# Sparse multi-head attention: the matmuls behind the softmax shifts, regrouped by row groups and banks

**Profile.** How to read it: one execution, slowest core, us unless ns; L and a number is a source line. 1 busy time by engine, 2 the same in 40 slices (tenths; PEclk the granted TensorE clock), 3 DMA queues, 4 the chain that set the end, 5 groups by cost and what they waited for, 6 DMA issues and landing times. The chain is left out here.

```text
span 2776.8 us, 44515 instructions; the slowest of 8 cores (2767.1 to 2776.8 us)
## 1 busy us (share of the span) xinstructions
PE 2468.5 (89%) x17455; PEld 1048.7 (38%) x17455; DVE 1796.6 (65%) x3754; ACT 1237.5 (45%) x1726; POOL 314.6 (11%) x335
## 2 busy tenths in 40 slices
PE   2998799999999887999999997889999997679799
PEld 0654223322236442322222444323322224334598
DVE  7367777777724686777776156877777742664764
ACT  0244356656643442656566335436656660202122
POOL 1241100000003310000000033100000000014100
PEclk9556799999985587999999756989999998779999
DMA  2000000000000000000000000000000002100132
GB/s 74 1 1 1 16 13 14 8 10 10 6 1 1 1 10 11 13 10 12 10 9 3 1 1 1 13 11 14 10 9 10 10 1 64 43 1 1 43 99 62
DMA packets 51122, 43.48 MB, mean 16 GB/s; under 512 B 19703, under 2 KB 45562, under 8 KB 50362
## 3 DMA queue, kind: packets, MB, share of 16 engines
q1 hardware_dynamic: 48898, 39.01, 5.3%
q10 hardware_dynamic: 2016, 1.64, 0.2%
HBM read 26.06 MB, written 0.29 MB: 9 GB/s over the span
## 5 line engine op out<-in xcount | busy, mean ns | idle before, releaser
L672 ACT ACTIVATE step_room<-ps,factors 128x768 f32<-128x768 f32 (+2 forms) x876 | 770.8, 882 | 629.2 <-PE ps L961 625.3
L1469 DVE TENSOR_REDUCE max_parts<-ps 128x1 f32<-128x512 f32 (+3 forms) x1488 | 850.8, 606 | 294.0 <-PE ps L922 285.3
L978 PE MATMUL ps<-step_room,V 128*32 128x384 f32 (+4 forms) x3504 | 722.4, 491 | 12.7 <-ACT step_room L672 7.4
L982 PE MATMUL ps<-step_room,ones 128*32 128x384 f32 (+4 forms) x3504 | 722.4, 491 | 0.0
L922 PE MATMUL ps<-K,kv_big 96*128 96x512 f16 (+3 forms) x1488 | 543.1, 372 | 46.6 <-DVE max_parts L1469 20.2
L961 PE MATMUL ps<-kv_big,K 98*128 98x384 f16 (+2 forms) x1752 | 425.5, 324 | 11.3 <-DMA kv_big<-shift 11.3
L922 PEld LDWEIGHTS ps<-K,kv_big 96*128 96x128 f16 (+2 forms) x1488 | 145.7, 100 | 570.5 <-DVE max_parts L1469 455.0
L978 PEld LDWEIGHTS ps<-step_room,V 128*32 128x32 f32 (+3 forms) x3504 | 127.0, 108 | 285.1 <-issue 205.3
L961 PEld LDWEIGHTS ps<-kv_big,K 98*128 98x128 f16 (+2 forms) x1752 | 164.5, 103 | 183.5 <-issue 99.8
L1458 DVE TENSOR_SCALAR step_room<-places,place 72x128 f16<-72x128 f16 (+12 forms) x624 | 201.7, 379 | 25.5 <-PE ps L901 23.2
L576 POOL TENSOR_TENSOR O<-O,sums 128x384 f32<-128x384 f32 (+2 forms) x54 | 48.4, 896 | 1465.2 <-DVE sums L1500 1465.2
(11 more groups left out here) (283 smaller groups left out, 2559.4 us busy)
## 6 DMA issues: line engine op xcount, KB each, us to landing
kv_big<-q_high SPq DMA_DIRECT2D x288, 24.0 KB, 1.8
filt<-in_phi SPq DMA_DIRECT2D x64, 108.0 KB, 2.6
m_in<-in_m_plus SPq DMA_DIRECT2D x16, 256.0 KB, 3.0
m_in<-in_m_minus SPq DMA_DIRECT2D x16, 256.0 KB, 3.4
kv_big<-q_low SPq DMA_DIRECT2D x144, 24.0 KB, 1.8
x<-in_x SPq DMA_DIRECT2D x2, 1152.0 KB, 10.8
up_w<-in_up SPq DMA_DIRECT2D x1, 2304.0 KB
kv_big<-q_high SPq DMA_DIRECT2D x96, 18.0 KB, 1.8
```

What stands on the lines that cost most here:

```text
L672: act.activation(probs[0:rows, slot, :, 0:s.QC], ps[0:rows, 2 * slot:2 * slot + 2, 0:s.QC], ACT.Exp, scale=factors[0:rows, 2:3]).then_inc( ...
L978: pe.matmul(ps[DH * j:DH * (j + 1), 4 + pair, 0:s.QC], V[s.index][0:rows, b, kt, hd * DH:(hd + 1) * DH], probs[0:rows, slot, j, 0:s.QC], s ...
L982: mm = pe.matmul(ps[64 + DH * j:64 + DH * (j + 1), 4 + pair, 0:s.QC], ones[0:rows, 0:DH], probs[0:rows, slot, j, 0:s.QC], start=kt == 0, s ...
L1469: free(dve.tensor_reduce(max_parts[0:s.P, place_, hd * s.QT + qt, k:k + 1], bank()[0:s.P, 0:size], AX, ALU.max))
```

**Starting point.**

| | us |
|---|---|
| runs of the kernel | 2777.02, 2779.39, 2878.88 (median 2779.39) |
| span of the profiled execution (slowest core) | 2776.8 |
| spans of the eight cores | 2767.1 to 2776.8 |

**Computes.**

```python
def psa(f, qw, qb, kw, kb, vw, vb, ow, ob):
    B, N, C = f.shape
    d = C // NUM_HEADS
    k = int(N * SPARSE_RATIO)
    Q = (f @ qw + qb).reshape(B, N, NUM_HEADS, d).transpose(0, 2, 1, 3)
    K = (f @ kw + kb).reshape(B, N, NUM_HEADS, d).transpose(0, 2, 1, 3)
    V = (f @ vw + vb).reshape(B, N, NUM_HEADS, d).transpose(0, 2, 1, 3)
    scores = jnp.einsum('bhnd,bhmd->bhnm', Q, K) / jnp.sqrt(jnp.float32(d))
    _, idx = jax.lax.top_k(scores.mean(axis=2), k)
    sV = jnp.take_along_axis(V, idx[..., None], axis=2)
    ss = jnp.take_along_axis(scores, idx[:, :, None, :], axis=3)
    aw = jax.nn.softmax(ss, axis=-1)
    o = jnp.einsum('bhnk,bhkd->bhnd', aw, sV)
    return o.transpose(0, 2, 1, 3).reshape(B, N, C) @ ow + ob
```

**Change tried.** The maxima matmuls read only the high f16 parts: 32 rows of the array instead of 96. The kept keys get a further copy, `K_heads`, in which head hd lies on partitions 32 hd to 32 hd + 31, as it does in `q_high`. The two heads of a pair are issued one behind the other, in two row groups and into the two work banks, after one wait until all earlier work in these banks has been reduced. The agenda counts pairs, and VectorE reduces two banks for each entry. The wait for the query stack moves from the maxima to the first scores of a round.

```diff
 def max_items(r):
-    return sum(PARTS[n][0].QT * len(PARTS[n][0].key_blocks) * HEADS for n in ROUND_PARTS[r])
+    return sum(PARTS[n][0].QT * len(PARTS[n][0].key_blocks) * HEADS // 2 for n in ROUND_PARTS[r])
...
             K = [sl(f"K{s.side}", [128, B, HEADS, s.KW], F16) for s in SCALES]
+            K_heads = [sl(f"K_heads{s.side}", [128, B, s.KW], F16) for s in SCALES]
...
+                    act.activation(K_heads[s.index][DH * hd:DH * hd + DH, b, :], K[s.index][0:DH, b, hd, :], ACT.Copy)
                     act.activation(K[s.index][DH:2 * DH, b, hd, :], K[s.index][0:DH, b, hd, :], ACT.Copy
                                    ).then_inc(copies_made, 1)
...
+            def await_queries(r):
+
+                pe.wait_ge(q_stack_in[r % Q_RING], q_loads[r % Q_RING].step(16 * QUERY_DMAS * len(ROUND_PARTS[r])))
+
             def maxima(r):
 
-                pe.wait_ge(q_stack_in[r % Q_RING], q_loads[r % Q_RING].step(16 * QUERY_DMAS * len(ROUND_PARTS[r])))
                 for n in ROUND_PARTS[r]:
-                    s, b = PARTS[n][0:2]
+                    s, b, c = PARTS[n][0:3]
+                    at = token(s, b, c)
                     for qt in range(s.QT):
                         for k0, size in s.key_blocks:
-                            for hd in range(HEADS):
-                                full(pe.matmul(bank()[0:s.P, 0:size],
-                                               queries(n)[0:3 * DH, hd, qt * s.P:(qt + 1) * s.P],
-                                               K[s.index][0:3 * DH, b, hd, k0:k0 + size], start=True, stop=True))
+                            for pair in range(2):
+
+                                pe.wait_ge(work_free, work.at)
+                                for hd in (2 * pair, 2 * pair + 1):
+                                    rows = slice(DH * hd, DH * hd + DH)
+                                    full(pe.matmul(ps[0:s.P, 6 + work.at % 2, 0:size],
+                                                   q_high[rows, at + qt * s.P:at + (qt + 1) * s.P],
+                                                   K_heads[s.index][rows, b, k0:k0 + size], start=True, stop=True))
                                 yield
...
                     if (pair, kt) == (0, 0):
 
+                        if m in ROUND_STEP:
+                            await_queries(PARTS[n][3])
                         pe.wait_ge(shift_in[0 if PARTS[n][4] else 1], 32 * (shifts_before(li, n) + 1))
...
                             for hd in range(HEADS):
                                 free(dve.tensor_reduce(max_parts[0:s.P, place_, hd * s.QT + qt, k:k + 1],
                                                        bank()[0:s.P, 0:size], AX, ALU.max))
-                                yield
+                                if hd % 2:
+                                    yield
```

**Forecast.** It took TensorE to set the attention stage's pace, then to wait serially on VectorE's reductions of both banks. Terms +60, +25, +15, +5 and -10 made +95 us, less a little for placement: 2868 us, 8 in 10 between 2815 and 2925.

**Effect.** Run time went up by 5.5%.

The changed kernel takes 2933 us where the kernel before takes 2778: a ratio of 1.055, 95% interval 1.0501 to 1.0598. It is slower.

A forecast was written before the change was run, and what follows sets the result against it.

The forecast's parts named there:

- a serial cycle of 1.75 us per pair: Attention stage, maxima pairs: 0.42 us to the first reduction, 1.29 for two reductions, then the release, about 1.75 us.
- best case for TensorE alone: Attention step with both row groups together: 1.65 - 0.46 + 0.23, plus some 0.1 for tiling, or 1.5 us.
- whether the matmuls overlap hardly matters: Maxima pair: the cycle contains only the first matmul's latency, so overlap of the two hardly changes it; no size given.
- 54 pairs in the layers' first rounds, +25 us: First round of each layer, where nothing else fills TensorE: 54 pairs at 1.75 instead of 1.29 us, +25 us.
- pairs beside the steps +60 us: Attention steps: some 400 pairs 512 wide, each 0.1 to 0.2 us later, +60 us.
- outputs between pairs +15 us: VectorE's outputs and divisions between two pairs now stall TensorE directly, +15 us.
- the later wait for the queries gives back 10 us: Query load, now awaited after the first maxima: -10 us.
- the key copy costs 5: The extra ScalarE copy per gather: +5 us.
- every term was priced at the upper clock: The whole sum, together +95 us: none of its terms mentions the granted clock.
- The strongest way to the other side: Some 400 steps: VectorE's cycle hidden, 0.15 us saved per step, about 2720 us; faster by over 2% given 0.07.

**Why the sign was right and the size wrong.**

**What happened.** The kernel became 5.5% slower (interval 5.0 to 6.0%), mainly because TensorE now waits until VectorE has reduced both work banks before it starts the next pair of maxima matmuls. With each matmul waiting for its own bank only, all else as changed, the kernel took 2857 us instead of 2933, so 76 of the 155 us went. With that wait alone put into the kernel before, with 96-row matmuls and no row groups, it took 4.65% more than before (3.9 to 5.4%). The two parts can be set side by side on core 1: four kernels take 2770 us (before), 2889 (the wait alone), 2854 (32-row matmuls in row groups, each waiting for its own bank) and 2928 (both, the change). So the wait costs 119 us alone and 74 on top of the 32-row matmuls, and these cost 84 us alone and 38 on top of the wait. A large part of what the 32-row matmuls cost is the clock: with them TensorE is longer at its lower clock, and the weighting and score matmuls, unchanged, took 64 us more busy time.

**Step: a serial cycle of 1.75 us per pair.** Right. The prediction added up 0.42 us from matmul to first reduction, 1.29 us for two reductions, and a release. The step after the change is 1.77 us against 1.65 before, and it is the same 1.77 us where the pair is two 96-row matmuls one after the other. With the reductions halved the step fell to 1.53 us and the whole kernel to 2767 us, 0.4% under the one before. The prediction's best case for TensorE alone had been 1.5 us; it counted 0.23 us for each maxima matmul, where the rows have 0.22 and 0.31 from its start to the next matmul's, and some 0.1 us for an added change of tiling. Measured, 1.65 less those 0.53, plus 0.32 for the pair up to the score matmul and 0.10 more from that to the weighting, makes 1.54.

**Step: whether the matmuls overlap hardly matters.** Right. They do overlap (two in 0.39 us, and the group's busy time fell from 543 to 291 us), and hardly any time came of it: a late round takes 36.4 us in the changed kernel and 36.9 with the wait alone and 96-row matmuls. The saving lies inside a step whose length VectorE sets.

**Step: 54 pairs in the layers' first rounds, +25 us.** Right in the sum. Both of its prices, 1.75 and 1.29 us, were too low, as the clock is at 1.2 GHz there in both kernels: a 512-wide pair takes 1.99 us a cycle against 1.39 for two items, and from the first maxima matmul to the first shifts it is 33.8 us where it was 24.7, 9 us a layer. Kernel after, then before:

```profile
314.25 0.60 PE L932 MATMUL ps<-K_heads,q_high 32*128 32x512 f16 x2 [1.38 <-DVE max_parts L1481]
316.24 0.61 PE L932 MATMUL ps<-K_heads,q_high 32*128 32x512 f16 x2 [1.38 <-DVE max_parts L1481]
```

```profile
311.31 1.21 PE L922 MATMUL ps<-K,kv_big 96*128 96x512 f16 x2 [0.19 <-DVE max_parts L1469]
312.70 1.21 PE L922 MATMUL ps<-K,kv_big 96*128 96x512 f16 x2 [0.19 <-DVE max_parts L1469]
```

**Step: pairs beside the steps +60 us, outputs between pairs +15 us.** About right, rather too low. A round at the upper clock is 1.8 us longer in the mean (eight rounds of the third layer, 14.4 us), which makes 59 us in the 33 rounds that have maxima beside them. The waits of the maxima matmuls behind VectorE's output writing rose from 9.4 to 25.7 us. With the wait alone put into the kernel before, the rounds of the three layers are 92 us longer, against these 75; a few us of that are the clock, which is at 1.2 GHz for 11 us a layer's steps there instead of 4.

**Step: the later wait for the queries gives back 10 us, the key copy costs 5.** Wrong, but small. Nothing came back: TensorE had been waiting at that place for ScalarE's copies of the keys, and with one more copy per head it waits 6.2 us a layer instead of 3.4, 8 us in all.

**Step: every term was priced at the upper clock.** This is the step that failed. The sum had +95 us, the measurement +155 (2933 us, above the stated 2815 to 2925), and no term held the clock. In the kernel before it was at 2.4 GHz within 10 us of the first weighting matmul of a layer and stayed there. After the change it was at 1.2 GHz for some 50 us, with one short rise, and fell again around rounds 5 and 6. From the first to the last weighting matmul of each layer that makes 178 us at 1.2 GHz in the three layers, where the kernel before has 12.

Idle time isn't enough to explain it: with the wait for both banks alone, TensorE was busy for 15.0 of 20 us and had the upper clock; with each matmul waiting for its own bank it was busy for 19.9 of 20 us and had the lower. What goes with it is the 32-row form: with the maxima matmuls of the kernel before cut from 96 rows to 32, and nothing else, the clock stayed at 1.2 GHz for 59 us behind a layer's first weighting matmul, in some layers for 144, with TensorE busy 20.0 of 20 us, and the kernel took 10.3% more (9.5 to 11.1%). A part of that is 0.10 us of TensorE's time at each change between 32-row and full-height matmuls, so that run shows the direction and not the price in the changed kernel. It isn't the form alone either: with each 32-row matmul waiting for its own bank the three layers had 142 us at 1.2 GHz instead of 178, and with the reductions halved 72.

The price in the changed kernel can be estimated. Its first and second layer differ by 20 us at 1.2 GHz and 5.1 us of time (0.26 us for each), the same two layers with each matmul waiting for its own bank by 29.4 and 10.4 us (0.35). For the 166 us that the change added, this makes 43 to 58 us. The unchanged matmuls fit it: the weighting and score matmuls take 1211.6 us (759.7 and 451.9) where they took 1147.6 (722.1 and 425.5), 64 us more, and only 9 us more where the wait alone was added, though busy times that overlap make this second figure a rough one. Taking some 50 us off core 1's 2928 gives an estimate of 2878 us, near the predicted 2868.

The Trainium skill, "TensorE: Matmul & The Clock Gate", section "What's actually happening", has the clock follow how busy the engine has been recently. The kernel before agrees (from 0.50 to 1.00 within 10 us of the first weighting matmul). The runs with 32-row matmuls don't, if busy is read as the profile's busy share: 20.0 of 20 us busy at 0.50. The measurement decides: in this kernel the busy share doesn't tell the clock.

**The strongest way to the other side** had been that VectorE's cycle would be hidden, 2720 us. It needed pairs further apart than a cycle; they are one to a step, and even with the reductions halved the kernel reached only 2767 us.

**What stays open.** The wait and the 32-row matmuls don't add up (119 and 84 us alone, 158 together), probably since the wait also hides what the row groups save and part of the changes of form; no run shows that division. How the 155 us divide between wait and clock to better than some 20 us was not settled. Nor was whether the clock follows the rows that the matmuls read or the changes of form that come with 32 of them; no run parted these two. Why it stays down for 29 us in one layer and 52 in another of the same kernel, or 59 and 144, no run shows.

**What to carry to other kernels.**

Before two buffers are turned into one pair behind one wait, add up the serial chain, producer's latency, both consumers, release: if it is longer than the step beside it, the pair sets the step, whatever the producer saves. Halving the busy time of an engine's matmuls is worth next to nothing where the next engine's cycle decides; here it fell by 252 us and the kernel became slower. Ask too how much of such a busy time is the engine's alone; here all but 35 us of the 252 had overlapped other matmuls. And a leaner matmul isn't free: check the granted clock and the changes of form around it before its saving is counted.

**What was not expected of the hardware.**

- With maxima matmuls over 32 rows TensorE stayed at 1.2 GHz longer, though busy for 20.0 of 20 us. Behind a layer's first weighting matmul it was 59 us, in some layers 144, with the matmuls cut to 32 rows alone; 29 or 52 us in two row groups, each waiting for its own bank; 22 to 28 us with the pair's wait and the reductions halved; 4 or 5 us with 96 rows, 9 to 13 with 96 rows and the pair's wait.
- A 32-row matmul between 98-row ones costs 0.10 us at each change: 0.32 instead of 0.22 us to the next score matmul, 0.43 instead of 0.33 us from it. Cut to 32 rows alone, the matmuls made a step of two of them 1.84 us long instead of 1.65. The Trainium skill, "TensorEngine Tiling (Array Packing)", section "Key Properties", says that changing the tiling mode, and not just the tile, drains the engine; the trace agrees, as far as a delay can show it, with these 0.10 us.
- Two 512-wide matmuls in two row groups and two banks take 0.39 us together, the time of one.
